# A hybrid layer stack on one Trainium2 core: mask work of the sampling loop moved to GpSimd, two attentions by halves on row and column tiles, tokens shifted by TensorE, shorter gating

## The chip, the cores and the metric

The kernel runs on one core of a Trainium2 chip. The metric is device time in microseconds (us), lower is better. Engines are named as the profile names them: PE (TensorE), PEld (its weight load), DVE (VectorE), ACT (ScalarE), POOL (GpSimd), SP (SyncE, which issues the DMAs).

## The reference

An input of 8 images of 16 x 16 pixels with 32 channels goes through six stages, each in float32. What is computed, cut to its core:

```
x = x + deform_conv(group_norm(x))      # 9 sampled points x 8 groups per pixel, softmax mask over the 9
x = conv_block(x)                       # 1x1 and 3x3 convolutions, hard_swish, leaky relu
t = x as 8 sequences of 256 tokens x 32
t = t + linear_attention(ln(t))         # q,k = elu+1; causal: num / den of running sums
t = t + spectral(ln(t))                 # sums of 16 causal filters, 4 lengths, and 3 shifted products
t = t + softmax_attention(ln(t))        # 256 x 256 per sequence
t = t + moe(ln(t))                      # 8 experts, best 2 by router, weights renormalised
```

In the deformable convolution each pixel, group and point has an offset, a bilinear weight over a padded image and a mask, `softmax` over its nine logits. In the linear attention `num = q (k v) cumulated` and `den = q k cumulated + 1e-6`, which the kernel computes as a 256 x 256 causal product per sequence. In the spectral stage `U = phi * u` (convolved along the tokens) is mixed by matrices per filter and summed. The last stage returns `sum over the best two of p_i / (p_1 + p_2) * (x W_i + b_i)`, added to the tokens.

## The kernel before, in words

One program is written per engine, and the order on an engine is the order in which its code is written. Engines meet only by semaphores, waited for with `wait_ge`. PS is the accumulator memory of PE, eight banks of 512 floats on each of 128 partitions, addressed as `PS[:, bank, columns]`. Tokens lie with 128 tokens on the partitions and 16 groups of 32 channels along the free axis; sequence `b` is `(bq, b2) = divmod(b, 2)`.

**The sampling loop** has 36 steps `q`, each for two of the 72 point chunks. In a step PE spreads the coordinates over the partitions (lines 1270 to 1274), ACT makes `abs`, `upper` and `hat_x` of them (lines 1047, 1041, 1053), DVE makes the row weights `mhat` (`tent`, line 710), PE sums image rows by `mhat` into `PS` (`rows_sum`, line 1284), DVE multiplies the sums by the column weights `hat_x` (`times_hat_x`, line 719), POOL adds the halves of each product where a step is `paired` (`add_points`, line 530), and PE sums columns on four column tiles (`columns_sum`, line 1300), which waits for POOL's `both_ready`. The coordinates and masks of each quarter of the images (a *unit*) have to be ready before the rows of its images are loaded. Unit 0 and 1 (half a quarter each) are worked out ahead of the loop, the units 2, 3 and 4 (a quarter each) inside it, beginning at the steps that `SPLIT_AT = {0: 2, 8: 3, 17: 4}` gives. In the loop DVE works out the softmax of a unit (maximum line 675, subtraction 676, sum 753, reciprocal 754, two multiplications 763 and 765), ACT the exponent and rounded parts, and POOL the remainders (`first_left`, lines 536 and 537; `second_left`, lines 542 and 543). SP loads image `b` once `low_parts` has reached its unit.

**The convolution block** follows (172.3 to 200 us of the profile). POOL's zeroing of buffers for later (`q_sel`, `u_hi`, `u_lo`, lines 559 and 561) stands in the same stretch.

**The linear attention** (about 200 to 242 us): the layer norm's factor is brought to the channel layout by a DVE copy (`ln2_a`, line 815) and four transposes. Queries are spread into `q_sel`, four copies of 512 columns each with 32 partitions filled and the rest zero, so that the products of scores use all 128 rows (`scores2`, lines 1428 and 1429). DVE masks the scores (`att2`, line 844); `values2` (line 1439) multiplies by `val2` with a column of ones for `den`. POOL computes `taps_lo` in one instruction (line 564) after ACT's `taps_hi` (line 1126). DVE then divides, adds, and norms all 512 columns at a time (lines 851 to 876), and writes `tok_4`, four copies of the normed tokens (line 882), which PE turns to channels (line 1461) so that partitions hold four copies. ACT and DVE write them to `u_hi` in a shifted place each, 32 partitions at a time (lines 1143 and 894), and DVE their remainders to `u_lo` (line 902).

**The spectral stage** (247.3 to 284 us) is 432 products of float32 rounded parts (line 1484) on PE, then 32 narrow products with the mixing matrices (line 1495), the norm on DVE, and turns to channels (`to_channels`, lines 1190 and 1503). `keep_clock(n)` is `n` products of no use (line 1190) that keep PE from falling idle.

**The softmax attention**: keys, values and a `q_sel` again by four ACT copies (line 1154); then per sequence scores (line 1525), maximum and its scaling (lines 937 and 938), two exponents (line 1168), four transposes (line 1536), a copy (lines 933 and 1161) and narrow products with the values (line 1546). A norm over all columns follows.

**The gating** is 22 DVE instructions on `[128, 16, 8]`, one after the other (lines 964 to 988); then DVE multiplies the experts' outputs by the gates in four units (`weighted`, line 993), PE sums over the experts for three units (`expert_sum`, lines 1580 and 1583), and DVE for the last (lines 999 and 1001).

## Time and profile before

| measure | value |
| --- | --- |
| median of 3 runs | 333.04 us (332.84 to 333.77) |
| the profiled execution's own time | 334.94 us |
| its span in the profile | 333.1 us |
| mean granted clock of PE | 0.939 |
| busy PE, DVE, ACT, POOL | 294.7, 241.4, 171.2, 115.8 us |

The span is what the trace covers, 1.8 us less than the execution's own time. A busy engine may still wait for its data, and PE's share holds the `keep_clock` products. The granted clock is given as a share of 2.4 GHz: 0.5 is 1.2 GHz.

### The profile page before, as it was taken

The page shows a single profiled execution, that of the slowest core. Times are in us where ns is not written, and L with a number is a line of the kernel's source. Part 1 is how long each engine was busy: PE and PEld are TensorE (multiplying, and loading weights), DVE is VectorE, ACT ScalarE, POOL GpSimd, SP SyncE. Part 2 cuts the span into 40 slices and gives each one's busy share as a digit, 9 for nine tenths or more (in the row PEclk, how much of TensorE's full clock was granted, in tenths as well). Part 3 has the DMA queues.
Part 4 walks back from the last instruction along what each step waited for, and adds up shares of the span by engine and source line. Part 5 has one row for each costly group of instructions (what it writes and reads, how often), then busy time and mean ns, then how long its engine had stood idle before and what let it go on. Part 6 is the DMA issues. An engine that isn't in the chain of part 4 may idle for free.

```text
span 333.1 us, 5399 instructions
## 1 busy us (share of the span) xinstructions
PE 294.7 (88%) x1987; PEld 196.6 (59%) x1987; DVE 241.4 (72%) x404; ACT 171.2 (51%) x324; POOL 115.8 (35%) x99
## 2 busy tenths in 40 slices
PE   8996679986999599999998979749999999999896
PEld 7575224332433234334335557749989999789776
DVE  4879797999699979999864361982699335464785
ACT  7645776876678768888812204600065030675301
POOL 4001458765756596998754000540000000000000
PEclk9999898997899979999999999965699997999999
DMA  5732424610033003300027396000000000000001
GB/s 199 163 39 40 79 37 166 109 36 2 1 73 73 0 0 73 73 1 2 0 61 231 130 153 82 0 2 0 0 2 0 2 0 2 0 4 0 0 2 32
DMA packets 42332, 15.54 MB, mean 47 GB/s; under 512 B 39289, under 2 KB 40578, under 8 KB 42050
## 3 DMA queue, kind: packets, MB, share of 16 engines
q1 hardware_dynamic: 42306, 15.20, 21.6%
q8 instruction: 16, 0.26, 0.4%
q14 instruction: 10, 0.08, 0.1%
HBM read 8.24 MB, written 2.49 MB: 32 GB/s over the span
## 4 chain that ended last, share of the span: by engine, by line
PE 51%; DVE 29%; ACT 12%; issue 5%; POOL 2%; DVEq 0%; ACTq 0%
PE PS L1284 11%; PE PS L1484 8%; DVE prod L719 7%; PE PS L1190 5%; PE PS L1300 4%; PE PS L1348 3%; DVE q_sel L836 3%; DVE mhat L710 3%; PE PS L1439 2%; ACT hat_x L1053 2%; PE PS L1546 2%; ACT upper L1041 2%; PE PS L1583 2%; PE PS L1525 1%; PE PS L1428 1%
## 5 line engine op out<-in xcount | busy, mean ns | idle before, releaser
L1284 PE MATMUL PS<-mhat,img 64*128 64x512 f32 (+1 forms) x320 | 84.5, 612 | 10.8 <-DVE prod L719 10.3
L719 DVE TENSOR_TENSOR prod<-PS,hat_x 128x1024 f32<-128x1024 f32 x72 | 87.3, 1214 | 6.7 <-PE PS L1284 6.6
L530 POOL TENSOR_TENSOR prod<-prod 128x512 f32<-128x512 f32 x62 | 78.8, 1275 | 37.9 <-DVE prod L719 37.6
L1047 ACT ACTIVATE abs_x<-PS 128x512 f32<-128x512 f32 x72 | 43.0, 598 | 30.1 <-PE PS L1271 27.8
L1284 PEld LDWEIGHTS PS<-mhat,img 64*128 64x128 f32 x320 | 28.7, 196 | 29.9 <-issue 16.7
L1190 PE MATMUL PS<-idle 128*128 128x128 f32 x318 | 44.5, 298 | 1.0 <-POOL idle L508 1.0
L1190 PEld LDWEIGHTS PS<-idle 128*128 128x128 f32 x318 | 42.2, 212 | 3.1 <-issue 2.1
L1053 ACT ACTIVATE hat_x<-abs_x 128x1024 f32<-128x1024 f32 x36 | 38.2, 1061 | 0.0
L710 DVE SCALAR_TENSOR_TENSOR mhat<-PS,upper 128x256 f32<-128x256 f32 x72 | 30.0, 418 | 8.5 <-ACT upper L1041 7.7
L1270 PEld LDWEIGHTS PS<-rows,above 48*128 48x128 bf16 x72 | 6.9, 96 | 41.0 <-issue 40.9
L1271 PE MATMUL PS<-rows,columns 33*128 33x512 bf16 x72 | 29.0, 403 | 0.0
L1300 PE MATMUL PS<-prod,deform 128*32 128x256 f32 x328 | 26.8, 407 | 1.2 <-DVE prod L719 0.6
L1041 ACT ACTIVATE upper<-PS 128x256 f32<-128x256 f32 x72 | 27.3, 379 | 0.0
L1270 PE MATMUL PS<-rows,above 48*128 48x256 bf16 x72 | 20.2, 280 | 6.0 <-ACT abs_x L1047 2.4
L1130 ACT ACTIVATE tok_v<-tok_v 128x16 f32<-128x16 f32 x3 | 0.6, 215 | 40.0 <-DVE tok_v L874 40.0
L1274 PE MATMUL PS<-rows,below 48*128 48x256 bf16 x72 | 20.1, 280 | 0.0
L564 POOL TENSOR_TENSOR taps<-taps,taps_hi 128x3840 fp32r<-128x3840 f32 x1 | 8.3, 8272 | 33.7 <-ACT taps_hi L1126 33.7
L1147 ACT ACTIVATE spec_sum<-PS 32x256 f32<-32x256 f32 (+2 forms) x16 | 6.0, 378 | 18.1 <-PE PS L1484 17.8
L1300 PEld LDWEIGHTS PS<-prod,deform 128*32 128x32 f32 x328 | 7.7, 110 | 12.3 <-issue 7.2
L914 DVE COPY spec_sum<-PS 32x256 f32<-32x256 f32 (+4 forms) x16 | 6.8, 426 | 10.4 <-PE PS L1484 10.1
L788 DVE TENSOR_SCALAR lin<-PS,bn_s,bn_b 128x256 f32<-128x256 f32 (+1 forms) x7 | 4.3, 620 | 13.4 <-PE PS L1348 11.4
L536 POOL TENSOR_TENSOR rest<-mxy,parts 128x576 f32<-128x576 f32 (+1 forms) x4 | 4.6, 1140 | 26.7 <-ACT parts L1062 26.7
(297 smaller groups left out, 501.8 us busy)
## 6 DMA issues: line engine op xcount, KB each, us to landing
taps<-taps_dram SPq DMA_DIRECT2D x16, 120.0 KB, 4.2
cblock<-cblock_dram SPq DMA_DIRECT2D x1, 1585.5 KB, 6.7
mix<-mix_dram SPq DMA_DIRECT2D x1, 1462.0 KB, 7.0
taps_dram<-taps_half SPq DMA_DIRECT2D x4, 256.0 KB, 3.6
taps_dram<-taps_half SPq DMA_DIRECT2D x4, 224.0 KB, 2.4
deform<-deform_dram SPq DMA_DIRECT2D x1, 788.5 KB, 6.6
matrices<-m_plus_dram SPq DMA_DIRECT2D x4, 128.0 KB, 4.0
matrices<-m_minus_dram SPq DMA_DIRECT2D x4, 128.0 KB, 4.0
```

The lines of the kernel that those rows point to most:

```text
L530: nc.gpsimd.tensor_tensor(prod[:, q % NPROD, k, :, 0], prod[:, q % NPROD, k, :, 0], prod[:, q % NPROD, k, :, 1], ALU.add).then_inc(both_re ...
L710: V.scalar_tensor_tensor(mhat[:, q % NBUF, slot * T:(slot + 1) * T], PS[:, Y_REP[slot], T:CHUNK], 0.0, upper[:, n % 2], ALU.max, ALU.min). ...
L719: V.tensor_tensor(prod[:, q % NPROD, k].rearrange("p h s t -> p h (s t)"), PS[:, S1 + 2 * k:S1 + 2 * k + 2, :], hat_x[:, q % NBUF], ALU.mu ...
L1041: A.activation(upper[:, slot], PS[:, Y_REP[slot], 0:T], ACT.Relu).then_inc(upper_ready, 1)
L1047: A.activation(abs_x[:, h], PS[:, X_REP, :], ACT.Abs).then_inc(abs_x_ready, 1)
L1053: A.activation(hat_x[:, q % NBUF], abs_x[:], ACT.Relu, bias=1.0, scale=-1.0).then_inc(hat_x_ready, 1)
L1190: M.matmul(PS[:, bank, 0:P], idle[:], idle[:], start=True, stop=True)
L1270: M.matmul(PS[:, Y_REP[slot], 0:T], above[0:YROWS, :], moving, start=True, stop=True)
L1271: M.matmul(PS[:, X_REP, :], columns[X0:X0 + XROWS, slot].rearrange("r c x -> r (c x)"), rows[X0:X0 + XROWS].rearrange("r b p t -> r (b p) ...
L1284: last = M.matmul(PS[:, S1 + 2 * k + h, c0:c1], img[half, b, k, :], mhat[half, q % NBUF, c0:c1], start=True, stop=True)
L1300: last = M.matmul(PS[tile * C:(tile + 1) * C, ACC, 0:T], d_("pick_g"), prod[:, q % NPROD, k, h, part], start=first, stop=(image_done(b) == ...
L1484: last = M.matmul(PS[:, BLOCK_BANK[x], 0:B * (t1 - s0)], w, u[:, :, at:at + t1 - s0], start=(u is u_hi and i == 0), stop=(u is u_lo and i ...
```

## The change

In the loop the units are now four halves and two quarters, begun at steps 0, 4, 8 and 17. DVE keeps the two reductions and the reciprocal of a unit; the subtraction, the multiplication by the reciprocal and that of the coordinates by the mask are POOL's, and the ACT and POOL parts of a unit are spread over steps q+1 to q+4, between POOL's two additions of a step. POOL zeroes only `hid_pad` and 44 columns per image after the loop.

In the linear attention `tA` (the hard_swish's 1/6) is folded into constants, the norm's factor is turned by 16 products on four column tiles, `k`'s relu is ACT's, `q_sel` is gone: `scores2` reads 32 rows of `q_lin` and `k_lin` on four row tiles. `values2` writes numerators and denominators to column tiles; ACT copies them out, PE turns them, and DVE norms by halves of 256 columns. `taps_hi` and `taps_lo` are computed in two pieces. The four shifted copies are made by 64 products of 32 weight columns into column tiles, so that `u_hi` and `u_lo` need three and two instructions of 128 partitions; leading columns that are zero are left out of the spectral products. The first half of the mixing, of its norm and of its turn stand within the second half of the spectral products.

In the softmax attention `q3` is scaled by ACT in two halves, scores use four row tiles, the maximum is reduced negated, four buffers hold the turned exponents, values are summed on column tiles, and the end is by halves as in the linear attention. The gating is 17 instructions, three of them ahead of the exponent's arrival. The last unit of the experts is multiplied in two halves, PE sums the first over the experts and DVE the second.

The diff, cut to what the prediction speaks of:

```diff
-        UNITS = [(0, slice(0, TH)), (0, slice(TH, NB))] + [(bq, slice(0, NB)) for bq in range(1, BQ)]
+        UNITS = [(bq, ns) for bq in range(2) for ns in (slice(0, TH), slice(TH, NB))] + [(bq, slice(0, NB)) for bq in (2, 3)]
+        UNIT_OF = (0, 1, 2, 3, 4, 4, 5, 5)
...
-        SPLIT_AT = {0: 2, 8: 3, 17: 4}
+        SPLIT_AT = {0: 2, 4: 3, 8: 4, 17: 5}
...
-                    sp.wait_ge(low_parts, 1 + b // B2)
+                    sp.wait_ge(low_parts, UNIT_OF[b])
...
             for q in range(NCH):
-                add_points(q)
-                if q - 2 in SPLIT_AT:
-                    first_left(SPLIT_AT[q - 2])
-                if q - 3 in SPLIT_AT:
-                    second_left(SPLIT_AT[q - 3])
+                add_points(q, 0)
+                if begun(q, 0):
+                    from_best(SPLIT_AT[q])
+                if begun(q, 4):
+                    my_lowest(SPLIT_AT[q - 4])
+                add_points(q, 1)
+                if begun(q, 1):
+                    masks(SPLIT_AT[q - 1])
+                    masked_rows(SPLIT_AT[q - 1])
+                if begun(q, 2):
+                    x_left(SPLIT_AT[q - 2])
+                    my_left(SPLIT_AT[q - 2])
+                if begun(q, 3):
+                    x_lowest(SPLIT_AT[q - 3])
...
-            nc.gpsimd.memset(q_sel[:], 0.0).then_inc(q_zero, 1)
             for u in (u_hi, u_lo):
-                nc.gpsimd.memset(u[:].bitcast(F32), 0.0).then_inc(shift_zero, 1)
-
-            pool.wait_ge(taps_hi_ready, 1)
-            nc.gpsimd.tensor_tensor(taps_lo, taps[:], taps_hi[:].bitcast(F32), ALU.subtract).then_inc(taps_lo_ready, 1)
+                nc.gpsimd.memset(u[:, :, 0:PAD + 12].bitcast(F32), 0.0).then_inc(shift_zero, 1)
+
+            for i, r in enumerate(TAP_ROWS):
+                pool.wait_ge(taps_hi_ready, i + 1)
+                pool.wait_ge((k2_ready, tok_normed)[i], 1 + i)
+                nc.gpsimd.tensor_tensor(taps_lo[:, r], taps[:, r], taps_hi[:, r].bitcast(F32), ALU.subtract).then_inc(taps_lo_ready, 1)
...
-                if q in SPLIT_AT:
-                    best_logit(SPLIT_AT[q])
...
+                if begun(q, 0):
+                    u = SPLIT_AT[q]
+                    V.tensor_reduce(averages(u)[0][0], logits_of(u).rearrange("t n p g -> t n g p"), AX.X,
+                                    ALU.max).then_inc(best_ready, 1)
                 times_hat_x(q, 1)
...
-                if q - 1 in SPLIT_AT:
-                    dve.wait_ge(inverse_ready, u - 1)
-                    step(V.tensor_tensor(logits, logits, inverse_all, ALU.mult))
-                    rows_y = points_of(u)[:, :, :, 2 * G:3 * G]
-                    V.tensor_tensor(rows_y, rows_y, logits, ALU.mult).then_inc(points_ready, 1)
+                if begun(q, 1):
+                    u = SPLIT_AT[q - 1]
+                    (total, _), (inverse, _) = averages(u)
+                    dve.wait_ge(exp_ready, u + 1)
+                    step(V.tensor_reduce(total, logits_of(u).rearrange("t n p g -> t n g p"), AX.X, ALU.add))
+                    V.reciprocal(inverse, total).then_inc(inverse_ready, 1)
...
-            step(hard_swish6(6, hid[:]))
-            V.tensor_scalar(tA[:], hid[:], 1.0 / 6.0, None, ALU.mult).then_inc(conv_ready, 1)
+            hard_swish6(6, hid[:]).then_inc(conv_ready, 1)
...
+            def values2(j):
+
+                pe.wait_ge(att2_ready, j + 2)
+                for s in range(TH):
+                    for den in range(2):
+                        for bq, b2, b in (by_row_tile(j), by_row_tile(j + 1)):
+                            tile = (bq + 2 * den) % BQ
+                            o = PS[tile * C:(tile + 1) * C, (NUM2_BANK, DEN2_BANK)[den][b2], s * P:T]
+                            w = idle[:, 0:C] if den else val2[:, (b2 * TH + s) * BQ + bq, :]
+                            last = M.matmul(o, w, att2[:, b, s * T:s * T + T - s * P], start=(s == 0), stop=(s == TH - 1))
+                last.then_inc(pv2_ps, 1)
...
+            for b2 in range(B2):
+                pe.wait_ge(tok_normed, b2 + 1)
+                for bq in range(BQ):
+                    k, o = 2 * b2 + bq // 2, bq % 2 * T
+                    for h in range(TH):
                         n = (b2 * TH + h) * BQ + bq
-                        last = M.transpose(PS[:, 2 * h + b // 4, (b % 4) * P:(b % 4 + 1) * P],
-                                           tok_4[:, n].rearrange("t j c -> t (j c)"), e_("ident"))
-                last.then_inc(shift_ps, 1)
+                        for j in range(4):
+                            w = min(P, T - h * P - 4 * j)
+                            last = M.matmul(PS[j * C:(j + 1) * C, k, o + h * P + 4 * j:o + h * P + 4 * j + w],
+                                            tok_n[0:w, n * C:(n + 1) * C], e_("ident")[0:w, 0:w], start=True, stop=True)
...
+                        if u is u_hi and x == NBLOCK // 2:
+                            mixers(0)
+                        if u is u_lo and x == NBLOCK // 2:
+                            half_to_channels(0)
...
             def expert_sum(n):
+
                 pe.wait_ge(expert_read, n + 1)
-                o = PS[:, EXPERT_BANK[n], 0:P]
-                M.matmul(o, e_("ident"), tT[:, n * P:(n + 1) * P], start=True, stop=False)
+                w = P if n < NB - 1 else 2 * C
+                o = PS[:, EXPERT_BANK[n], 0:w]
...
-            for n in range(NB - 1):
+            for n in range(NB):
                 expert_sum(n)
```

POOL's order at the unit that begins with step 8, before: from the additions of steps 9 and 10 to the unit's last remainder (`mxy` are coordinates and logits, `parts` the rounded parts, `rest` what they leave).

```order
L530 TENSOR_TENSOR prod<-prod 128x2x256 x12
L536 TENSOR_TENSOR rest<-mxy,parts 128x36x2x8
L537 TENSOR_TENSOR rest<-mxy,parts 128x36x8
L530 TENSOR_TENSOR prod<-prod 128x2x256 x2
L542 TENSOR_TENSOR parts<-rest,parts 128x36x16
L543 TENSOR_TENSOR parts<-rest,parts 128x36x8
```

POOL's order at the same unit in the change, from its subtraction to its last remainder.

```order
L553 TENSOR_TENSOR mxy<-mxy,soft 128x36x8
L583 TENSOR_TENSOR parts<-rest,parts 128x18x16
L546 TENSOR_TENSOR prod<-prod 128x2x256 x3
L559 TENSOR_TENSOR mxy<-mxy,soft_r 128x36x8
L564 TENSOR_TENSOR mxy<-mxy 128x36x8
L546 TENSOR_TENSOR prod<-prod 128x2x256 x2
L568 TENSOR_TENSOR rest<-mxy,parts 128x36x8
L573 TENSOR_TENSOR rest<-mxy,parts 128x36x2x8
L546 TENSOR_TENSOR prod<-prod 128x2x256 x2
L578 TENSOR_TENSOR parts<-rest,parts 128x36x8
L546 TENSOR_TENSOR prod<-prod 128x2x256
L583 TENSOR_TENSOR parts<-rest,parts 128x36x16
```

Seven instructions of a unit instead of four stand between POOL's additions, three of them (the rows `mxy<-`) new on this engine; the last remainder of the unit before also falls into this stretch.

DVE's order in the linear attention before, from the keys to the first instructions of the norm (`att` are the masked scores, `tok_q` the weighed values).

```order
L828 SCALAR_TENSOR_TENSOR k_lin<-k_exp,k_lin 128x512
L830 TENSOR_TENSOR val<-PS,mix 128x16x32
L836 SCALAR_TENSOR_TENSOR q_sel<-q_exp,q_lin 32x512
L844 TENSOR_TENSOR att<-PS,mix 128x384
L836 SCALAR_TENSOR_TENSOR q_sel<-q_exp,q_lin 32x512
L844 TENSOR_TENSOR att<-PS,mix 128x384 x2
L836 SCALAR_TENSOR_TENSOR q_sel<-q_exp,q_lin 32x512
L844 TENSOR_TENSOR att<-PS,mix 128x384 x5
L851 TENSOR_SCALAR den<-PS 128x8 x2
L853 RECIPROCAL rden<-den 128x16
L856 TENSOR_TENSOR tok_q<-PS,rden 128x256 x2
L861 TENSOR_TENSOR tT<-tT,tok_q 128x512
```

The same stretch of DVE in the change, to the end of the first half's norm.

```order
L872 SCALAR_TENSOR_TENSOR k_lin<-k_exp,k_lin 128x512
L874 TENSOR_TENSOR val<-PS,mix 128x512
L881 TENSOR_TENSOR att<-PS,mix 128x384 x8
L917 TENSOR_SCALAR den<-PS 128x2x2 x2
L919 RECIPROCAL rden<-den 128x8
L895 TENSOR_TENSOR tok_q<-PS,rden 128x256
L896 TENSOR_TENSOR tT<-tT,tok_q 128x256
L899 TENSOR_REDUCE tok_s<-tT 128x8
L900 SCALAR_TENSOR_TENSOR tok_c<-tok_s,tT 128x256
L902 TENSOR_TENSOR tok_q<-tok_c 128x256
L903 TENSOR_REDUCE tok_v<-tok_q 128x8
```

The three writes of `q_sel` that stood among the masked scores are gone, the eight masked scores stand in one run, and the rows from `den` to `tok_v` come once for each half.

PE's last rows in the change, the sums over the experts.

```order
L1755 MATMUL PS<-tT,early 128x128
L1758 MATMUL PS<-pr,early 128x128 x8
L1755 MATMUL PS<-tT,early 128x128
L1758 MATMUL PS<-pr,early 128x128 x8
L1755 MATMUL PS<-tT,early 128x128
L1758 MATMUL PS<-pr,early 128x128 x8
L1755 MATMUL PS<-tT,early 128x64
L1758 MATMUL PS<-pr,early 128x64 x8
```

Before, the list ends after the third pair of rows; the last pair, of 64 columns, is added.

## Rows read from the trace of the kernel before

**Rows 1.** The page: the chain that ended last, by engine.

```profile
PE 51%; DVE 29%; ACT 12%; issue 5%; POOL 2%; DVEq 0%; ACTq 0%
```

**Rows 2.** Windows: stretch and length, busy PE, PEld, DVE, ACT, POOL; clock; DMA.

```profile
33.91:68.30 34.39, 28.00 (x188) 11.19 (x188) 29.40 (x41) 25.96 (x51) 21.48 (x20) 0.90 0.46 103
68.30:91.92 23.62, 19.55 (x126) 7.66 (x120) 19.78 (x28) 16.43 (x33) 16.34 (x14) 0.86 0.01 1
104.56:126.37 21.81, 17.64 (x122) 6.45 (x114) 19.00 (x28) 15.89 (x32) 15.71 (x14) 0.92 0.01 2
140.90:147.06 6.16, 6.16 (x46) 2.06 (x44) 6.04 (x10) 5.38 (x11) 5.92 (x6) 1.00 0.00 0
172.30:211.16 38.86, 34.65 (x171) 24.11 (x171) 17.91 (x33) 11.57 (x17) 6.22 (x5) 1.00 0.70 140
211.16:247.34 36.18, 28.88 (x163) 27.68 (x161) 25.15 (x31) 5.83 (x7) 8.27 (x1) 0.72 0.00 0
247.34:290.92 43.58, 43.56 (x327) 42.08 (x328) 24.43 (x41) 14.53 (x28) 0.00 (x0) 0.96 0.01 1
290.92:312.99 22.07, 20.36 (x162) 19.16 (x161) 13.64 (x29) 11.50 (x38) 0.00 (x0) 1.00 0.01 1
312.99:322.80 9.81, 9.51 (x57) 8.29 (x58) 6.85 (x24) 2.68 (x4) 0.00 (x0) 1.00 0.01 2
322.80:333.10 10.30, 6.84 (x57) 6.22 (x55) 6.84 (x6) 0.83 (x3) 0.00 (x0) 1.00 0.09 25
```

**Rows 3.** Timeline of DVE, 42 to 51 us: start, us, operation.

```profile
42.54 0.79 DVE L753 TENSOR_REDUCE soft<-mxy 128x32 f32<-128x288 f32 x1
43.37 0.35 DVE L754 RECIPROCAL soft_r<-soft 128x32 f32<-128x32 f32 x1
...
45.04 1.42 DVE L763 TENSOR_TENSOR mxy<-mxy,soft_r 128x288 f32<-128x288 f32 x1
46.49 0.46 DVE L765 TENSOR_TENSOR mxy<-mxy 128x288 f32<-128x288 f32 x1
```

**Rows 4.** Timeline of POOL, 42 to 60 us.

```profile
44.88 1.27 POOL L530 TENSOR_TENSOR prod<-prod 128x512 f32<-128x512 f32 x1 [1.34 <-DVE prod L719]
...
50.85 1.27 POOL L536 TENSOR_TENSOR rest<-mxy,parts 128x576 f32<-128x576 f32 x1
52.09 0.75 POOL L537 TENSOR_TENSOR rest<-mxy,parts 128x288 f32<-128x288 f32 x1
```

**Rows 5.** Timeline of POOL, 172 to 221 us.

```profile
174.49 2.02 POOL L561 MEMSET u_hi<- 128x2304 f32 x1
...
212.29 8.27 POOL L564 TENSOR_TENSOR taps<-taps,taps_hi 128x3840 fp32r<-128x3840 f32 x1 [33.68 <-ACT taps_hi L1126]
```

**Rows 6.** Timeline of DVE, 172 to 180 us.

```profile
174.61 2.04 DVE L794 TENSOR_SCALAR relu<-lin 128x256 f32<-128x256 f32 x1
...
178.55 0.29 DVE L794 TENSOR_SCALAR relu<-lin 128x256 f32<-128x256 f32 x1
```

**Rows 7.** Timeline of DVE, 207 to 248 us.

```profile
211.74 0.68 DVE L836 SCALAR_TENSOR_TENSOR q_sel<-q_exp,q_lin 32x512 f32<-32x512 f32 x1
...
213.04 8.06 DVE L836 SCALAR_TENSOR_TENSOR q_sel<-q_exp,q_lin 32x512 f32<-32x512 f32 x1
221.13 1.02 DVE L844 TENSOR_TENSOR att<-PS,mix 128x384 f32<-128x384 f32 x2
...
236.04 0.76 DVE L856 TENSOR_TENSOR tok_q<-PS,rden 128x256 f32<-128x256 f32 x2
```

**Rows 8.** Groups by line and shape: count, busy us, mean ns of one.

```profile
L1300 PE MATMUL PS<-prod,deform 128*32 128x256 f32 x328 | 26.8, 407 | 1.2 <-DVE prod L719 0.6 <-POOL prod L530 0.2 <-ACT sampled L1057 0.2
L1583 PE MATMUL PS<-pr,early 128*128 128x128 f32 x48 | 5.8, 275 | 0.0
L1495 PE MATMUL PS<-mix,spec_sum 128*128 128x32 f32 x32 | 4.0, 288 | 0.0
L1229 PE MATMUL PS<-early,ln_std 128*32 128x128 f32 x32 | 1.1, 276 | 0.2 <-DVE ln_std L636 0.2
```

788 lines of the change are left out of this document (448 added, 340 removed).

## The prediction, made before the change was run

> **What bounds the kernel now.** Four views, in this order. The chain of waits, summed by engine, says that no single engine bounds the span: half of it is PE, over a quarter DVE [rows 1]. So the windows by stage come next [rows 2]. The reader is to compare each window's busy times with its length. An undisturbed stretch of the loop takes 3.08 us a step (two steps in 6.16), with PE full, DVE nearly so (6.04) and POOL too (5.92). The first three windows run from the first product of step 0 to that of step 8, from 8 to 13 and from 17 to 22, so at that pace they would take 24.64, 15.4 and 15.4 us. They take 34.39, 23.62 and 21.81: longer by 9.75, 8.22 and 6.41, or 24.4 us that are the units' and the start's. No engine is full in them, and the clock is granted at 0.86 to 0.92, not 1.00. Third, the timelines of DVE and POOL show what the units do there [rows 3, 4] and what stalls DVE behind the loop [rows 5 to 7]. Fourth, the groups by shape give PE's prices [rows 8]. Of the windows behind the loop, that of the linear attention is the odd one: 36.18 us with DVE 25.15 busy, POOL in one long instruction, and the clock at 0.72.
>
> **The change, part by part.** All against the profiled execution, span 333.1.
>
> *Loop.* DVE now pays for a quarter 0.79 + 0.79 + 0.35 = 1.93 (the maximum taken at the price of the sum) and loses both multiplications, 1.42 + 0.46, and a subtraction taken at the same 0.46 [rows 3]. The 1.42 was itself a stall: it began at 45.04 and ended with POOL's addition, 44.88 + 1.27 [rows 4]. POOL takes three instructions of 288 columns per quarter more, .75 each, beside 2 x .75 + 2 x 1.27 that it has already: 6.3 us in steps q to q+4. Its additions take 2.54 of 3.08 us a step, so five steps leave 2.7 free; up to 3.6 us are late, and PE's column sums, which wait for the additions, with them. I take half, 1.8, as the product buffers let PE run ahead by about a step. A quarter then costs 1.93 + 1.8 = 3.7, and a half unit about 1.0 with no backlog. The loop's start I put at 2.4: 9.75 less the mean of the two other units, 7.3. After: 2.4 + 2 x 1.0 + 2 x 3.7 = 11.8 in place of 24.4, a gain of **12.6**. Ends: no backlog at all, 2.4 + 2.0 + 3.9 = 8.3, gain 16; the whole backlog with each unit (half of it with a half unit) and 2 us of slowed clock with each quarter, 2.4 + 2 x 2.8 + 2 x 7.5 = 23, gain 1.5. Rows of a half unit's images are loaded by the unit's own count now, and no longer wait for more than they need.
>
> The Trainium skill's "GPSIMD Engine Reference", section Engine selection, says that elementwise work on two inputs belongs on VectorE, GPSIMD being about twice as slow. The rows show .75 against .46 for 288 columns, 1.6 times; by the page's ratio the backlog would be near its upper end, and the loop's gain about 6, the time 303, between my forecast and rival (a).
>
> *Loop's end to the first scores* (38.86). POOL's zeroing of `u_hi` held a 0.29 us DVE instruction for 2.04 [rows 5, 6]: 1.75 gone, as 44 columns per image remain. `tA`, the copy of the norm's factor and the relu of `k` leave the chain, three DVE instructions of 512 columns, at most 0.68 each [rows 7]; I take 1.85 in all. Sum **-3.6**, ends -1.8 and -4.
>
> *First scores to the spectral products* (36.18). Before, one of three writes to `q_sel` took 8.06 instead of 0.68 beside POOL's `taps` of 8.27, begun at 212.29 [rows 5, 7]; PE, whose scores wait for that write, was then granted a low clock (0.72 over the window). After, forward: first scores 0.6, eight masked scores at 1.02/2 = 0.51, 4.1; the last values, 16 records at 0.06, 0.9; sums copied (two of 256 columns at 0.38) and turned (four at 0.12), 1.3 (6.9); two halves of the norm, each nine instructions, six of them of 256 columns at 0.76/2 = 0.38 and three short ones at about 0.3, a little over 3.2, with gaps 3.3 each (13.5); root, two reciprocals at 0.35 or less and two normed halves at 0.38, 1.6 (15.1); the shift of the second half, 64 records at 1.1/32 = 0.035, is 2.2 (17.3); `u_hi` as two 512-column instructions 1.4, and handing over 0.4 (19.1). **-17.1**. `taps_lo` costs nothing if its first piece (3.9 us by columns) ends before the halves begin and its second (4.4) lies under the spectral products: it waits for `k` and for the normed tokens. If it slides onto the halves, DVE loses up to 4. Ends: -13 (that slide) and -20.
>
> The Trainium skill's "SBUF — State Buffer", section SBUF: two separate sides, says that a DVE instruction in a two-port mode or with two SBUF inputs and one of GpSimd exclude each other for the whole of the instruction; the 8.06 beside the 0.68, and 2.04 beside 0.29, agree. By it the new waits of `taps_lo` matter as much as its cut, and a piece begun among the halves' SBUF-only instructions would stop them as one, not slow them.
>
> *Spectral products to the first exponent* (43.58). Half of the mixing, norm and turn slide under PE's products, and zero columns go; PE is full here (43.56), but part of that is `keep_clock` over the norm. The second half's norm, keys and queries remain in line, so I take little: **-1.5**, ends 0 and -5.
>
> *Exponents to normed tokens* (22.07). PE's 64 narrow records at 4.0/32 = 0.125 (8.0 us) become 32 at .082 to .16 (2.6 to 5.1), and eight scalings of the maximum go from DVE. But copies and exponents on ACT and DVE (11.50 and 13.64 busy) take turns, and the sums must be copied and turned at the end. **-2.0**, ends 0 and -5.
>
> *Normed tokens to gates* (9.81). Five of 22 gating instructions at 6.85/24 = 0.285 and some 0.04 between go: -1.6, and half a microsecond from the roots by halves: **-2.1**, ends -1 and -3.
>
> *Gates to the end* (10.30). A fourth `expert_sum` stands on PE behind the third. A sum has 16 + 2 records at 5.8/48 = 0.121, or 2.2 us; at 64 columns it is 1.1 if time goes by columns, but the nearest row, 32 columns at 0.125, says that it does not. DVE's reduction is halved, 1.0 less, off PE's path. **+2.0**, ends 0 and +2.2 [rows 8].
>
> Sum: -12.6 - 3.6 - 17.1 - 1.5 - 2.0 - 2.1 + 2.0 = **-36.9**. The profiled execution took 334.94, 1.8 more than its span and 1.9 above the runs' median; its own time would be 298.0, and the median about **296.1**.
>
> **Rivals.** (a) POOL becomes the bound of the loop. For it: POOL 5.92 of 6.16 in undisturbed steps. Against it: some steps of the loop have no pair to add, and POOL catches up there. It starts when backlogs of two units meet (steps 0, 4, 8). It decides where POOL's lateness passes what the product buffers hold, about a step. The loop then gains 3 instead of 12.6: 306. (b) The clock stays low in the linear attention, or pieces of `taps_lo` stop the halves. For it: PE has short work and long waits there, and rows 2 show 0.72. 13 us of new work at half clock costs some 6, the slide 4: 302 to 306. (c) It goes slower than before. Place: PE; mechanism: records on narrow tiles (about 328 in shift, scores, values, turned factor) run neither side by side nor at full clock. At 0.035 to 0.08 they are about 15 us in my sum. One after the other they are 0.12 each, 39 us, +24; at half clock 0.24 and 79, +64: 360. It decides above (36.9 + 15)/328 = 0.16 a record. Against it: four tiles in rows 8 take 0.082 for 256 columns, and 0.035 for 128. (d) More is gained: no backlog and the longer ends elsewhere: about 287.
>
> The Trainium skill's "TensorEngine Tiling (Array Packing)", section Key Properties, says that a switch of tiling mode drains TensorE. It would speak for (c), as the change has many such switches; in rows 8 column tiles alternate with full-width work in each step of the loop, and PE is full at 6.16 all the same.
>
> **How the numbers follow.** Forecast 0.55, within 290 to 302; (a) 0.15; (b) 0.15; (d) 0.09; (c) 0.03; not doing what it says 0.03 (within 0.3%, about what a measurement of this kernel can tell from none). The range takes in (a), (b) and (d): 285 to 308. Faster by over 0.3%: .55 + .15 + .15 + .09 = .94, and the remaining two cases .03 each.
>
> **What would show it.** Right: the steps behind a unit run at about 3.1 to 4 us; no DVE instruction of 256 columns in the linear attention takes over 1 us; the stretch from the first scores to the spectral products is 17 to 21 us at a clock near 1; PE ends with a fourth sum. Wrong: POOL idle nowhere from step 0 to 13, with PE waiting on its additions; DVE stretched beside `taps_lo`; records of the shift at 0.12 or more; a spectral stretch that grows through the mixing set into it.

## The result, and the profile after

The changed kernel took 302.94 us in the median of four runs (301.07 to 304.80), the kernel before 333.4: a ratio of 0.909, with a 95% interval from 0.902 to 0.917. A median is taken over all executions; a ratio with its interval leaves out those more than 1.5% above the fastest of the same kernel. The forecast was 296.1, so 6.8 us more than forecast remain. The profiled execution is the quickest of the four (301.07, span 299.3); the span fell by 33.8 us, where the sum of terms had 36.9. The other 3.7 us are not a stretch of the program: the profiled execution of the kernel before lies 1.9 us above the 333.04 that the forecast starts from, that of the changed one 1.9 below its median.

The page of the changed kernel, the chain and the granted clock in 40 slices:

```profile
PE 56%; DVE 17%; POOL 11%; ACT 8%; issue 5%; DMA 1%; SPq 0%; DVEq 0%; ACTq 0%
...
PEclk9999979999999999999999999999999998879999
```

VectorE's share of the chain fell from 29% [rows 1] to 17%, and GpSimd's rose from 2 to 11%. The windows of the changed kernel at the same places of the program as [rows 2] (stretch and length; busy PE, PEld, DVE, ACT, POOL; clock; DMA); the first four are the steps 0 to 8, 8 to 13, 13 to 17 and 17 to 22 of the loop:

```profile
34.14:63.99 29.85, 26.24 (x188) 10.80 (x188) 27.04 (x41) 25.61 (x54) 22.99 (x26) 0.94 0.41 99
63.99:81.42 17.43, 16.09 (x122) 6.16 (x114) 16.64 (x25) 16.09 (x34) 17.25 (x18) 1.00 0.19 35
81.42:95.23 13.81, 12.59 (x104) 5.07 (x100) 12.24 (x17) 10.85 (x22) 10.30 (x10) 1.00 0.47 88
95.23:112.56 17.33, 15.99 (x122) 6.16 (x114) 16.55 (x24) 15.60 (x32) 16.05 (x15) 1.00 0.00 1
159.71:196.51 36.80, 34.08 (x192) 23.66 (x191) 15.05 (x30) 11.77 (x19) 1.12 (x4) 1.00 0.76 148
196.51:214.78 18.27, 17.13 (x292) 14.77 (x291) 11.66 (x32) 6.34 (x10) 8.40 (x2) 1.00 0.01 3
214.78:256.88 42.10, 40.09 (x316) 38.89 (x316) 20.21 (x43) 9.62 (x24) 0.07 (x1) 0.96 0.00 1
256.88:278.95 22.07, 19.66 (x130) 13.54 (x130) 13.14 (x28) 11.61 (x40) 0.00 (x0) 0.85 0.00 1
278.95:286.30 7.35, 7.11 (x45) 6.13 (x44) 5.19 (x19) 2.68 (x4) 0.00 (x0) 1.00 0.01 2
286.30:299.30 13.00, 10.78 (x88) 10.26 (x86) 5.95 (x7) 1.05 (x4) 0.00 (x0) 1.00 0.07 20
```

Taken together, with the loop from its first product to GpSimd's first zeroing behind it (172.39 in the kernel before, 159.80 in this one):

| stretch | before | after | forecast | measured |
| --- | --- | --- | --- | --- |
| ahead of the loop's first product | 33.91 | 34.14 | 0 | +0.2 |
| loop | 138.48 | 125.66 | -12.6 | -12.8 |
| loop's end to first scores | 38.77 | 36.71 | -3.6 | -2.1 |
| first scores to spectral products | 36.18 | 18.27 | -17.1 | -17.9 |
| spectral products to first exponent | 43.58 | 42.10 | -1.5 | -1.5 |
| first exponent to normed tokens | 22.07 | 22.07 | -2.0 | 0.0 |
| normed tokens to gates | 9.81 | 7.35 | -2.1 | -2.5 |
| gates to the end | 10.30 | 13.00 | +2.0 | +2.7 |

Three rows fall short of the forecast, by 0.7 to 2 us. In each of them TensorE, or what it is given to do, turned out to be the wait. First, the clock in the softmax attention. Windows of the changed kernel (as above: length; busy PE, PEld, DVE, ACT, POOL; clock; DMA), and two lines of PE's timeline:

```profile
256.00:258.00 2.00, 0.38 (x4) 0.18 (x2) 1.89 (x4) 1.99 (x6) 0.00 (x0) 1.00 0.00 0
258.00:260.00 2.00, 1.77 (x12) 1.31 (x14) 0.44 (x1) 2.00 (x9) 0.00 (x0) 0.88 0.00 0
260.00:266.00 6.00, 6.00 (x28) 3.22 (x26) 2.08 (x4) 3.54 (x14) 0.00 (x0) 0.50 0.00 0
266.00:272.00 6.00, 5.40 (x42) 3.14 (x38) 3.11 (x6) 2.69 (x10) 0.00 (x0) 0.97 0.01 3
```

```profile
258.04 0.63 PE L1679 MATMUL PS<-early,pr 128*128 128x128 f32 x4 [1.67 <-ACT pr L1273]
259.45 2.03 PE L1661 MATMUL PS<-k,q 32*128 32x256 f32 x8
```

The same place in the kernel before:

```profile
288.58 2.76 PE L1525 MATMUL PS<-k,q_sel 128*128 128x256 f32 x12
292.08 0.63 PE L1536 MATMUL PS<-early,pr 128*128 128x128 f32 x4 [0.75 <-ACT pr L1168]
```

TensorE has 0.38 us of work in the two microseconds in which ScalarE loads its table and makes the first exponents, and waits 1.67 us for them. From 260 to 266 the granted clock is 0.50 (1.2 GHz), and TensorE is full; eight records of scores in that stretch take 2.03 us. In the kernel before, the table load stands at the same place, but TensorE has 2.76 us of scores over it and waits only 0.75; the clock is 1.00 there [rows 2]. The changed kernel has its first scores done sooner, and so the longer wait. Second, the first scores. Timelines of DVE (first line) and PE:

```profile
194.86 0.69 DVE L872 SCALAR_TENSOR_TENSOR k_lin<-k_exp,k_lin 128x512 f32<-128x512 f32 x1
...
194.18 2.40 PE L1298 MATMUL PS<-idle 128*128 128x128 f32 x20
196.51 1.58 PE L1540 MATMUL PS<-q_lin,k_lin 32*128 32x256 f32 x24
```

VectorE has the keys ready at 195.55, but the scores begin at 196.51: TensorE is in the twenty records (ten products) of no use that keep it busy over this wait, and they end after it. Third, the end. Timelines of DVE and PE:

```profile
286.30 4.68 DVE L1054 TENSOR_TENSOR pr<-PS,gate 128x1024 f32<-128x1024 f32 x5
...
288.93 0.38 PE L1755 MATMUL PS<-tT,early 128*128 128x128 f32 x2
295.13 1.95 PE L1758 MATMUL PS<-pr,early 128*128 128x64 f32 x16
```

The gates are ready 2.5 us sooner, and VectorE has multiplied the first unit by about 287.5; but TensorE does the experts' products until 288.9, and its four sums of 2.0 us follow only then. In the kernel before, TensorE waited 0.73 us for VectorE's first unit there:

```profile
324.08 0.49 PE L1580 MATMUL PS<-tT,early 128*128 128x128 f32 x2 [0.73 <-DVE pr L993]
```

What the forecast said would be seen is there otherwise: the steps behind a unit run at 3.5 us (17.43 and 17.33 for five), no instruction of 256 columns in the linear attention takes longer than 0.42 us, the zeroing no longer holds the 0.29 us instruction [rows 6], and the shift costs 3.68 us for its 128 records:

```profile
203.64 0.42 DVE L896 TENSOR_TENSOR tT<-tT,tok_q 128x256 f32<-128x256 f32 x1
...
209.99 3.68 PE L1591 MATMUL PS<-early,tok_n 128*32 128x128 f32 x128
```

### The profile page after: what moved, and what is told of

It reads as the page before. It is cut to its first block, busy times and chain, and to the rows that moved or that the text cites. A ratio compares the mean times of both kernels' runs of the same rounds, so it can differ in the third digit from the quotient of the medians.

```text
span 299.3 us, 5666 instructions
## 1 busy us (share of the span) xinstructions
PE 274.5 (92%) x2111; PEld 175.8 (59%) x2111; DVE 210.0 (70%) x394; ACT 167.1 (56%) x334; POOL 118.4 (40%) x115
## 4 chain that ended last, share of the span: by engine, by line
PE 56%; DVE 17%; POOL 11%; ACT 8%; issue 5%; DMA 1%; SPq 0%; DVEq 0%; ACTq 0%
PE PS L1629 9%; PE PS L1298 8%; PE PS L1392 7%; POOL prod L546 6%; DVE prod L771 5%; PE PS L1408 4%; PE PS L1456 3%; DVE mhat L762 3%; ACT hat_x L1119 3%; PE PS L1758 2%; ACT upper L1107 2%; PE PS L1661 2%; PE PS L1470 2%; PE PS L1679 1%; PE PS L1689 1%
## 5 line engine op out<-in xcount | busy, mean ns | idle before, releaser
L1392 PE MATMUL PS<-mhat,img 64*128 64x512 f32 (+1 forms) x320 | 80.3, 584 | 4.4 <-DVE prod L771 3.9
L1298 PE MATMUL PS<-idle 128*128 128x128 f32 x280 | 39.8, 298 | 1.0 <-POOL idle L524 1.0
L1392 PEld LDWEIGHTS PS<-mhat,img 64*128 64x128 f32 x320 | 27.5, 189 | 22.0 <-issue 15.6
L1298 PEld LDWEIGHTS PS<-idle 128*128 128x128 f32 x280 | 37.3, 210 | 4.2 <-issue 3.1
L1408 PE MATMUL PS<-prod,deform 128*32 128x256 f32 x328 | 25.5, 389 | 3.2 <-POOL prod L546 2.3
L1379 PE MATMUL PS<-rows,columns 33*128 33x512 bf16 x72 | 28.0, 389 | 0.0
L616 POOL TENSOR_TENSOR taps<-taps,taps_hi 128x1792 fp32r<-128x1792 f32 (+1 forms) x2 | 8.6, 4280 | 45.5 <-ACT taps_hi L1208 35.6
L1382 PE MATMUL PS<-rows,below 48*128 48x256 bf16 x72 | 19.5, 271 | 0.0
L1236 ACT ACTIVATE spec_sum<-PS 32x256 f32<-32x256 f32 (+2 forms) x16 | 6.0, 376 | 17.9 <-PE PS L1629 17.7
L1408 PEld LDWEIGHTS PS<-prod,deform 128*32 128x32 f32 x328 | 7.5, 108 | 13.7 <-issue 6.5
L837 DVE TENSOR_SCALAR lin<-PS,bn_s,bn_b 128x256 f32<-128x256 f32 (+1 forms) x7 | 4.3, 620 | 13.7 <-PE PS L1456 11.6
L568 POOL TENSOR_TENSOR rest<-mxy,parts 128x144 f32<-128x144 f32 (+1 forms) x5 | 2.9, 582 | 26.5 <-ACT parts L1127 26.5
L1191 ACT ACTIVATE taps_half<-PS 128x512 f32<-128x512 f32 (+1 forms) x8 | 4.7, 597 | 11.2 <-DMA taps_dram<-taps_half 8.4
```

Of the source, the lines that this page charges most:

```text
L1298: M.matmul(PS[:, bank, 0:P], idle[:], idle[:], start=True, stop=True)
L1379: M.matmul(PS[:, X_REP, :], columns[X0:X0 + XROWS, slot].rearrange("r c x -> r (c x)"), rows[X0:X0 + XROWS].rearrange("r b p t -> r (b p) ...
L1392: last = M.matmul(PS[:, S1 + 2 * k + h, c0:c1], img[half, b, k, :], mhat[half, q % NBUF, c0:c1], start=True, stop=True)
L1408: last = M.matmul(PS[tile * C:(tile + 1) * C, ACC, 0:T], d_("pick_g"), prod[:, q % NPROD, k, h, part], start=first, stop=(image_done(b) == ...
```

## The experiments

Each edit is made on the changed kernel unless it says otherwise. Each was timed beside the kernel before. Code that is left out of an edit is marked by three dots. A length of a stretch is that of the profiled execution.

**The changed kernel again.**

> The changed kernel once more, as the base of the three runs beside it. Its first four times were 301.07 to 304.80, with mean granted clocks of 0.977, 0.972, 0.966 and 0.972. If the spread belongs to the clock, times here fall between 301 and 305 again and the slower executions show the lower clock; if the first four were chance, the times here agree within 1 us.

301.82 us (301.07 to 303.19), with the granted clock at 0.977 in three executions and 0.972 in one, which is the slowest. Of the eight executions of this kernel the clock is 0.977 in those from 301.07 to 301.88, and 0.966 to 0.972 in those from 302.26 to 304.80. The spread goes with the clock in the main, but not in full: at 0.972 the times are 302.26, 303.19 and 304.80. The profile, with the same stretch at 0.50, repeats to 0.1 us in every stretch.

**The clock in the softmax attention.**

```diff
             pe.wait_ge(k3_ready, B2)
+            keep_clock(7, 0)
             turn3(0)
```

> Seven products of no use on TensorE ahead of the first turn of exponents in the softmax attention, where it stood idle from 256.4 to 258.0 us of the profile of the change (a table load and the first exponents); the clock was 0.50 from 260 to 266. Theory A, the half clock took what the change should have given there: the stretch from the first exponent to the last normed tokens falls from 22.07 to about 19, the kernel by 2 to 3.5 us. Theory B, ScalarE and VectorE, which take turns, set the pace: the clock rises, but the stretch stays within 0.7 us of 22.07.

297.87 us against 301.82 on the same chip; the four executions have clocks of 0.988 to 0.994, each above all eight of the kernel without the edit. The stretch from the first exponent to the normed tokens takes 18.93 us. A window, then PE's timeline of this run:

```profile
258.00:264.00 6.00, 5.74 (x44) 3.63 (x44) 2.87 (x5) 5.51 (x22) 0.00 (x0) 1.00 0.00 0
```

```profile
256.20 1.80 PE L1298 MATMUL PS<-idle 128*128 128x128 f32 x14
259.42 1.13 PE L1661 MATMUL PS<-k,q 32*128 32x256 f32 x8
```

The same eight score records that took 2.03 us in the changed kernel take 1.13. Theory A holds: at full clock the change gives 3.1 us in this stretch, more than the 2.0 forecast, and the half clock took all of it. One caution: the clock does not fall there in each execution. Ten of the profiles here are of programs that are the same in this stretch and have the same wait ahead of it (0.38 us of work in two). The mean clock of the stretch and its length in them:

| mean clock | length | profiles of |
| --- | --- | --- |
| 1.00 | 18.92 to 18.93 | shorter waits, last unit by VectorE, masks back, place of VectorE's part |
| 0.92 | 20.51 | three quarters, units together |
| 0.85 | 22.05 to 22.08 | the changed kernel twice, taps' waits out |
| 0.78 | 23.23 | all three undone |

So what a low clock costs here is shown; that the seven products prevent it is said by the clocks of all four executions here and of five of the last version below (0.988 and above), not by one profile. Without them such clocks come too, but only in some executions (0.994 and 0.988 in two of the four of the next run). The spans of this profile and of the changed kernel's differ by 3.2 us: 3.1 less here, 1.0 less in the stretch ahead of it, where the clock stayed up behind the mixing, and 1.0 more up to the loop's end, since its first product came later.

**Shorter waits.**

```diff
-            keep_clock(5)
+            keep_clock(2)
             pe.wait_ge(rstd2_ready, 1)
...
-            keep_clock(10, 4)
+            keep_clock(5, 4)
...
-            keep_clock(20, 0)
+            keep_clock(17, 0)
...
             mixers(1)
-            keep_clock(13)
+            keep_clock(10)
```

> The products of no use that TensorE does while it waits are shortened in four places where they ended after what it waited for: 5 to 2 ahead of the turned factor, 10 to 5 ahead of the first scores of the linear attention, 20 to 17 ahead of the shift, 13 to 10 ahead of the second half's turn to channels. Theory A, they had become the wait: 0.5 + 0.9 + 0.4 + 0.7, about 2.5 us less. Theory B, TensorE falls idle there and the clock drops behind it: no gain, or a loss of up to 3 us, with a granted clock below 1 in the linear attention or the softmax attention's head.

297.21 us. The stretch to the first scores falls from 36.71 to 35.31 and the linear attention from 18.27 to 17.91; that is 1.8 us of the edit. Timelines of DVE and PE of this run:

```profile
195.32 0.69 DVE L872 SCALAR_TENSOR_TENSOR k_lin<-k_exp,k_lin 128x512 f32<-128x512 f32 x1
...
194.64 1.28 PE L1298 MATMUL PS<-idle 128*128 128x128 f32 x10
196.06 1.58 PE L1540 MATMUL PS<-q_lin,k_lin 32*128 32x256 f32 x24
```

The keys are ready at 196.01 and the scores begin at 196.06: the wait is what it waits for again. Theory A holds for three of the four places. The fourth gave nothing: with 10 products and a clock of 1 TensorE waits 1.05 us for VectorE's norm, and the stretch is 41.06 us, where the run above, with 13 products, has 41.05. What looked like too long a filler there was a filler at half clock. The rest of the 4.6 us goes with the clock: in the two profiles, 1.0 us behind the mixing and 3.2 in the softmax attention, at 1.00 in both. The executions of this run have it anywhere from 0.994 (296.08 us) to 0.971 (299.19).

**The last unit summed by VectorE.** (The waits that go with it, on ScalarE and for the last store, are changed too.)

```diff
-            weighted_by_gate(n, 0, 2)
-            weighted_by_gate(n, 2, BQ)
+            weighted_by_gate(n, 0, BQ)
...
-            for n in range(NB):
+            for n in range(NB - 1):
                 expert_sum(n)
```

> The last part of the change undone alone: VectorE multiplies the last unit of the experts whole and sums all of it, TensorE does three sums. Theory A, the fourth sum is what ends last: TensorE ends 2.0 us earlier, VectorE at about 293.2 of the changed kernel's clock, well ahead of it, and the kernel is 1.9 us faster. Theory B, VectorE's reduction of 1.93 us and its addition become the end: within 0.5 us of the changed kernel.

300.38 us, 1.4 less than the changed kernel beside it, with executions that overlap (298.40 to 301.66, and 301.07 to 303.19). The stretch is the better evidence: it takes 11.60 instead of 13.00. Timeline of DVE and PE of this run:

```profile
291.56 1.94 DVE L1064 TENSOR_REDUCE moe<-pr 128x128 f32<-128x1024 f32 x1
...
293.77 1.95 PE L1757 MATMUL PS<-pr,early 128*128 128x128 f32 x16
```

VectorE is done at 293.8, TensorE with its third sum at 295.7. Theory A holds in kind: the split of the last unit made the kernel slower. It is 0.5 short of the 1.9 expected: from the end of the last sum to that of the span it is 2.8 us here and 2.2 in the changed kernel, whose last sum is of half a unit. And 1.3 of the 2.7 stay: the experts' products, which now end after the gates.

**The masks back on VectorE.** GpSimd's three instructions of a unit are taken out of its program, and VectorE has them:

```diff
                 if begun(q, 0):
                     u = SPLIT_AT[q]
-                    V.tensor_reduce(averages(u)[0][0], logits_of(u).rearrange("t n p g -> t n g p"), AX.X,
-                                    ALU.max).then_inc(best_ready, 1)
+                    best_logit(u)
...
-                    V.reciprocal(inverse, total).then_inc(inverse_ready, 1)
+                    step(V.reciprocal(inverse, total))
+                    step(V.tensor_tensor(logits_of(u), logits_of(u), averages(u)[1][1], ALU.mult))
+                    rows_y = points_of(u)[:, :, :, 2 * G:3 * G]
+                    V.tensor_tensor(rows_y, rows_y, logits_of(u), ALU.mult).then_inc(points_ready, 1)
```

> In the loop of the changed kernel the subtraction, the multiplication by the reciprocal and that of the rows by the mask go back from GpSimd to VectorE, at the places where the two reductions stand; the sizes of the units and the steps at which they begin stay. Theory A, it was the move to GpSimd that freed the loop: VectorE pays about 1.4 us more for a quarter and 0.8 for a half unit, and more where it stands beside GpSimd's additions, so the loop is 4 to 7 us longer. Theory B, the spreading over steps and the halves did it, and elementwise work belongs on VectorE: the loop changes by less than 1.5 us, and GpSimd's lateness behind the units goes.

307.58 us in the median; the loop takes 132.2 us, 6.6 more than in the change. Steps 0 to 8 take 32.97 (29.85), 8 to 13 20.01 (17.43), 17 to 22 20.46 (17.33). Steps 13 to 17 take 12.63, against 13.81 in the change: GpSimd's lateness is gone, as theory B had it, and is worth 1.2 us a quarter, far less than VectorE's time. Theory A holds. Some of the 6.6 is clock, which is 0.92 in steps 17 to 22 here and 1.00 in the change; in the loop of the kernel before, that difference is 1.6 us (below, with the place of VectorE's part). In the changed kernel the lateness looks like this (POOL, the unit that begins with step 8):

```profile
66.91 0.82 POOL L553 TENSOR_TENSOR mxy<-mxy,soft 128x288 f32<-128x288 f32 x1
68.36 3.75 POOL L546 TENSOR_TENSOR prod<-prod 128x512 f32<-128x512 f32 x3
73.09 0.80 POOL L564 TENSOR_TENSOR mxy<-mxy 128x288 f32<-128x288 f32 x1
```

An addition that needs 1.28 us stands behind 0.82 and 0.75 of unit work, and three of them in a row follow without a pause.

**Three quarters instead of halves.**

```diff
-        SPLIT_AT = {0: 2, 4: 3, 8: 4, 17: 5}
+        SPLIT_AT = {0: 2, 8: 3, 17: 4}
```

(with the units and the rows' waits of the kernel before)

> The units of the loop are again three quarters begun at the steps 0, 8 and 17, with everything else as in the change. Theory A, the size matters little once the masks are GpSimd's: the first eight steps get longer by under 1 us. Theory B, a whole quarter at the start makes GpSimd late while the loop fills: the first eight steps take 2 to 4 us more than the 29.85 of the change.

299.9 us; the loop takes 126.2 us, 0.6 more than with halves, all of it in steps 0 to 8 (30.38). Theory A: the halves matter little. That the run is not slower than the changed kernel goes with the clock, 0.983 to 0.988 in three of its four executions; its softmax attention takes 20.51 us.

**Units put together again.** GpSimd's and ScalarE's parts of a unit, at the ends of their steps:

```diff
                 add_points(q, 0)
-                if begun(q, 0):
-                    from_best(SPLIT_AT[q])
-                if begun(q, 4):
-                    my_lowest(SPLIT_AT[q - 4])
                 add_points(q, 1)
+                if begun(q, 0):
+                    from_best(SPLIT_AT[q])
...
                 if begun(q, 3):
                     x_lowest(SPLIT_AT[q - 3])
+                    my_lowest(SPLIT_AT[q - 3])
```

> In the loop of the changed kernel the work of a unit on GpSimd and ScalarE is put together again: GpSimd's instructions behind both additions of a step, its two last remainders in step q+3, ScalarE's two high parts at the end of step q+2 and its two middle parts at the end of q+3; VectorE's part and the sizes of the units stay. Theory A, the spreading is the other half of the loop's gain, beside the masks' move (6.6 us): the loop is 2 to 5 us longer, in the steps behind 0, 8 and 17. Theory B, it gives nothing, as GpSimd does the same work in all: less than 1 us, and the rest of the gain was VectorE's stall of 1.42 and the clock that fell behind it.

301.43 us; the loop takes 127.0, 1.4 more. Between the theories: the steps behind 8 and 17 take 19.55 and 18.72 (17.43 and 17.33), but 1.2 and 0.8 come back in the steps after them. A line of ACT of this run:

```profile
71.20 0.44 ACT L1099 ACTIVATE mxy<-mxy 128x288 f32<-128x288 f32 x1 [1.35 <-POOL mxy L553]
```

ScalarE waits 1.35 us for GpSimd's subtraction, which now stands behind the additions.

**All three undone, and the place of VectorE's part.** The first run undoes masks, spreading and halves together. The second also moves VectorE's sum and reciprocal ahead of the second product and leaves the multiplications behind its tent, and puts ScalarE's exponent at the end of the step ahead, as in the kernel before:

```diff
+                if begun(q, 1):
+                    u = SPLIT_AT[q - 1]
+                    (total, _), (inverse, _) = averages(u)
+                    dve.wait_ge(exp_ready, u + 1)
+                    step(V.tensor_reduce(total, logits_of(u).rearrange("t n p g -> t n g p"), AX.X, ALU.add))
+                    V.reciprocal(inverse, total).then_inc(inverse_ready, 1)
                 times_hat_x(q, 1)
```

> All three parts of the loop's change undone together on the changed kernel: masks on VectorE, units put together, three quarters begun at 0, 8 and 17. One at a time they made the loop longer by 6.6, 1.4 and 0.6 us, 8.6 in all, of the 12.8 that the change gained. Theory A, the parts are independent and the missing 4.2 us are something else in the program: the loop is 8 to 9.5 us longer than the 125.7 of the change. Theory B, together they leave TensorE without work for long enough that its clock falls, as in the kernel before (0.50 from 79.7 to 86.0 us): the loop is 11 to 13.5 us longer, with stretches at half clock behind steps 8 and 17.

> As the run before (masks on VectorE, units together, three quarters), and besides VectorE's sum and reciprocal stand ahead of the second product of a step again, its two multiplications behind that product's tent, and ScalarE's exponent at the end of the step ahead, as in the kernel before. The loop took 133.1 us in the run before and 138.5 in the kernel before. Theory A, the missing 5.4 us lie in that place: a multiplication there stands beside GpSimd's addition and takes 1.42 instead of 0.46, TensorE waits longer and its clock falls behind it; the loop takes 137 to 140 us, with a stretch at half clock after step 9. Theory B, the place is worth only the stall, 1 us for a unit: 134 to 136.5 us. Theory C, the loop is as in the run before and the 5.4 belong to something else of the program.

The first took 310.21 us with a loop of 133.1, 7.4 longer than the change: below both theories' bounds for it, and less than the three parts one at a time (8.6). The second took 311.17 with a loop of 137.7, against 138.48 in the kernel before: by its number theory A of the second, but see below. VectorE's timelines, the second run first, then the first run; last a window of the second run:

```profile
80.42 1.42 DVE L810 TENSOR_TENSOR mxy<-mxy,soft_r 128x288 f32<-128x288 f32 x1
```

```profile
77.22 0.46 DVE L808 TENSOR_TENSOR mxy<-mxy,soft_r 128x288 f32<-128x288 f32 x1
```

```profile
80.00:84.00 4.00, 1.74 (x9) 0.83 (x11) 3.97 (x7) 2.81 (x8) 1.72 (x2) 1.00 0.00 0
84.00:88.00 4.00, 4.00 (x19) 1.17 (x17) 2.91 (x4) 1.48 (x4) 3.81 (x4) 0.58 0.01 4
```

At that place the multiplication takes 1.42 us as in [rows 3], since GpSimd's addition runs from 80.26 to 81.53; a little earlier it takes 0.46. TensorE had 1.74 us of work in the four microseconds from 80 on, and the clock is 0.58 in the next four. The three moves together are worth 4.6 us of the loop here (137.7 less 133.1), of which the three collisions are 3 x 0.96 = 2.9. That the clock is the rest is what the windows suggest, and another profile supports it. The next run has the loop of the kernel before, instruction for instruction, with its three collisions of 1.4 us, and its loop takes 135.85 us, not 138.48: steps 8 to 13 take 22.47 at a clock of 0.92 (23.62 at 0.86 in [rows 2]), and steps 17 to 22 take 20.22 at 1.00 (21.81 at 0.92). So the loop of the kernel before differs by 2.6 us between two executions, and the place is worth 2.8 to 4.6 us; 135.85 lies in theory B's bounds.

**One wait in the kernel before.**

```diff
             pool.wait_ge(taps_hi_ready, 1)
+            pool.wait_ge(q2_ready, BQ)
             nc.gpsimd.tensor_tensor(taps_lo, taps[:], taps_hi[:].bitcast(F32), ALU.subtract).then_inc(taps_lo_ready, 1)
```

> One wait alone, put into the kernel before: GpSimd's subtraction of the taps starts only when VectorE has written the last queries. Theory A, the stretch's 17.9 us came mostly of that collision and of the clock that fell behind it: the write of 8.06 us goes back to 0.7, the clock stays near 1, and the kernel before gets 10 to 13 us faster. Theory B, the halves and tiles were needed: VectorE wins its 7.4 us, but the clock still falls or the subtraction then delays the norm, and no more than 6 us are gained.

321.68 us in the median, with executions from 317.79 (clock 0.983, the profiled one) to 325.52 (0.953), and a ratio of 0.953 (0.941 to 0.965) to the kernel before. The linear attention takes 22.47 us instead of 36.18. Lines of DVE and POOL, and a window, of this run:

```profile
210.44 0.68 DVE L837 SCALAR_TENSOR_TENSOR q_sel<-q_exp,q_lin 32x512 f32<-32x512 f32 x1
220.74 1.18 DVE L862 TENSOR_TENSOR tT<-tT,tok_q 128x512 f32<-128x512 f32 x1
...
213.05 8.31 POOL L565 TENSOR_TENSOR taps<-taps,taps_hi 128x3840 fp32r<-128x3840 f32 x1 [37.05 <-DVE q_sel L837]
```

```profile
217.00:223.00 6.00, 6.00 (x56) 6.00 (x56) 3.79 (x9) 0.00 (x0) 4.36 (x1) 1.00 0.00 0
```

The write of 8.06 us [rows 7] takes 0.68, and the clock stays at 1.00 through the stretch. The sum of 512 columns at 220.74 still loses half a microsecond to the end of GpSimd's instruction. Theory A, and a little beyond it: 13.7 of the 17.9 us of this stretch are one wait of GpSimd. The other 4.2 are left for the tiles, the halves and the shift by TensorE, which were not tried one by one.

**The taps' waits taken out.**

```diff
-                pool.wait_ge((k2_ready, tok_normed)[i], 1 + i)
```

> In the changed kernel the two pieces of the taps' remainder on GpSimd wait for the rounded taps alone, no longer for the keys and the normed tokens. Theory A, a piece beside VectorE's work on two operands of SBUF stops it: the second piece (4.57 us) starts by about 201 and stands beside the first half's norm, so the linear attention gets 1 to 3 us longer. Theory B, VectorE's instructions of 256 columns slip between: the stretch stays within 0.5 us of 18.27.

302.72 us; the linear attention takes 19.07, 0.8 more, just short of theory A. Lines of DVE and POOL of this run:

```profile
205.72 1.58 DVE L895 TENSOR_TENSOR tT<-tT,tok_q 128x256 f32<-128x256 f32 x1
...
198.51 8.51 POOL L615 TENSOR_TENSOR taps<-taps,taps_hi 128x1792 fp32r<-128x1792 f32 x2 [35.60 <-ACT taps_hi L1207]
```

Both pieces run in one stretch from 198.51 to 207.02, and the first sum of two SBUF operands, 0.42 us in the changed kernel, waits for their end.

**A version with what was learned.** The edits of three runs above are in it: the seven products ahead of the first turn, the three shorter waits that helped, and the last unit summed by VectorE. New are four products ahead of the second half's mixing:

```diff
+            keep_clock(4)
             mixers(1)
             keep_clock(13)
```

> Together on the changed kernel: seven products of no use ahead of the first turn of exponents, four ahead of the second half's mixing where TensorE stood idle for 1.0 us, the three shorter waits (5 to 2, 10 to 5, 20 to 17), and the last unit of the experts summed by VectorE alone. If the parts add up: 1.8 us from the waits, 1.4 from the end, 3.1 from the clock in the softmax attention and 1.0 from the clock behind the mixing, so 302 goes to about 294.5, with granted clocks of 0.988 or more in every execution. If the clock only falls elsewhere instead: about 298, with executions at 0.977.

294.13 us in the median of six runs, a ratio of 0.877 (0.872 to 0.882) to the kernel before, where the changed kernel has 0.909 (0.902 to 0.917) and, taken again, 0.903 (0.899 to 0.907). Five executions lie between 293.48 and 294.74 with clocks of 0.988 to 0.994; the sixth took 307.81 at 0.849, and why is not known. The page's clock in 40 slices:

```profile
PEclk9999779999999999999999999999999999999999
```

The parts add up as expected (294.5): 35.31, 17.90, 41.05, 18.93 and 11.54 us in the stretches concerned. What is left below full clock is the start of the loop: 0.57 from 30 to 34 us, behind four microseconds with 1.70 us of work, and 0.57 from 40 to 44, behind four with 1.71, in which TensorE waits for ScalarE's first coordinates.

## Why the prediction was right or wrong

The measured 302.94 lies within the stated 285 to 308, but outside the 290 to 302 of the forecast and within the 302 to 306 of rival (b). What (b) has as its cause, a low clock, did occur, but at a place that it did not name.

**Loop (-12.6; measured -12.8).** The size came out, in part by luck: against the other profile of the old loop (135.85, above) the gain is 10.2. Most of its reasons did come out: a quarter costs 3.2 us now (2.0 in its own five steps and 1.2 in the next four, which take 13.81 against 12.64 in the kernel before), where the prediction had 3.7 (1.93 of VectorE and 1.8 of lateness). The start with its two halves costs 5.2 instead of 4.4. The step that was taken too simply is where the 24.4 us before came from. The prediction saw the 1.42 as a stall of a microsecond; the runs showed that its place is worth 2.8 to 4.6 us of loop, more than spreading and halves together (2.0), since the clock can fall behind it. Two halves in place of a quarter at the start are worth 1.7 by its prices (2 x 1.0 for 3.7), and were worth 0.6. GpSimd takes 0.80 us for what VectorE does in 0.46. The rule of the Trainium skill's "GPSIMD Engine Reference", section Engine selection, agrees in its direction (1.7 times, not quite two). By that rule the prediction had worked out a loop gain of about 6 and a time of 303; the time is near the measured one by coincidence, as the loop gained 10.2 to 12.8. With the masks on VectorE the loop was 6.6 us longer. The likely reason is that VectorE stands on the chain in each step, and GpSimd only behind a unit.

**Loop's end to the first scores (-3.6; -2.1).** The zeroing gave 1.5 of its 1.75. The failing step is "`tA`, the copy of the norm's factor and the relu of `k` leave the chain": the first gave 0.5, the others nearly nothing, for the chain ended in TensorE's filler, which had been cut to the old waits. With shorter fillers 1.4 of the missing 1.5 us came.

**First scores to the spectral products (-17.1; -17.9).** The working went forward through the new chain and met it within a microsecond, as two differences cancel in part: the second normed half was ready 13.6 us after the first scores, where the prediction had 15.1, but the shift then took 3.5 us more, where it had 2.2, since the records of both halves stand in line there. The rule on the shared port in the Trainium skill's "SBUF — State Buffer" (section SBUF: two separate sides) agrees: 1.58 instead of 0.42 us with GpSimd beside it, ending 0.3 us behind GpSimd's instruction. What the prediction did not say is that 13.7 us of it needed only one wait.

**Spectral products to the first exponent (-1.5; -1.5).** The size came out in these two profiles, both at a mean clock of 0.96. At 1.00 it is 41.05 in the change (the run with the seven products) and 42.75 in the kernel before (the run with one wait): 1.7 less. A low clock behind the mixing costs this stretch 1.0 us in the changed kernel, and 2.7 (43.73 at 0.92) in the run with the last unit summed by VectorE.

**First exponent to normed tokens (-2.0; 0.0).** The failing step: rival (b) placed the low clock in the linear attention. It was in the softmax attention, behind a wait that the change itself made longer (1.67 us for 0.75), as the first scores are done sooner and the table load stays. At full clock the term is -3.1. This step, the first scores and the start of the last sums are what the forecast of the span had wrong.

**Gates (-2.1; -2.5) and the end (+2.0; +2.7).** The fourth sum cost TensorE the 2.0 us that the prediction said, and leaving it out gave 1.4. But the prediction had the sums begin with the gates. They begin with the end of the experts' products, which the shorter gating uncovered: 2.6 us behind the gates, 1.3 in the kernel before, so about 1.3 of the 2.5 us were given back in the next stretch.

**From the profile to the median.** The prediction put the median 1.9 us below the profiled execution, as in the kernel before. In the changed kernel it is 1.9 above. This step alone is 3.7 of the 6.8 us missed.

**Narrow tiles (rival c).** 128 records of the shift took 3.68 us at a clock of 1.00, 0.029 each, less than the 0.035 of the sum and far from the 0.12 of this rival. The rule on the drain in the Trainium skill's "TensorEngine Tiling (Array Packing)", section Key Properties, is on a change of the tiling mode and not of the tile alone. The shift changes only the tile from one product to the next, so these times neither bear the rule out nor speak against it.
